# Copying the values of a local attention from PSUM: on ScalarE, or on VectorE between the clipped norms and the rotation of the queries

## The chip, the cores and the metric

The kernel runs on one core of a Trainium2 chip. A core has TensorE (PE), VectorE (DVE), ScalarE (ACT), GpSimd (POOL) and SyncE (SP), which here only issues transfers. Each engine works through its own queue in order and is held up only by waits on semaphores. The metric is the device time of one execution in microseconds (us), the median over runs.

## The reference

The program is one gated block on 64 sequences of 64 tokens of 128 channels: a cross attention of 16 heads, then two layers of a local transformer. The change lies in the attention of these two layers. Cut to that:

```python
def _layer(x, wqkv, qs, ksc, wo, lg, lb, w1, b1, w2, b2):
    h = shift_token(x)
    q, k, v = jnp.split(h @ wqkv, 3, axis=-1)        # to 8 heads of 64
    q = l2norm(q) * qs
    k = l2norm(k) * ksc
    q, k = rotary_xpos(q, k)
    o = local_attention(q, k, v)                     # softmax(q k) v in windows of 64
    x = x + o @ wo
    ...                                              # LayerNorm, gated MLP, residual
for l in range(2):
    x = _layer(x, ...)
x = x + jnp.tanh(g_ffn[0]) * x_ffn
```

The values `v` need neither norm nor rotation. After their product they only have to get from PSUM into SBUF, in fp32, to be weights of the product with the probabilities.

## The kernel before

The cross attention takes about the first half of the time. Then come, twice, an attention phase of 32 tiles and a MLP phase of 8 groups. One attention tile holds two sequences, so 128 rows of tokens on the 128 partitions. The order of the work is written out by hand: each engine has a function `att_tile(need, t, s4)`, which `att_loop` calls for t = -1 to 31, with tiles 8 to 27 in a hardware loop of four tiles a turn. `drain` then holds the last steps. `need(semaphore, count)` is the only thing that joins the engines.

Within one call for tile t the engines work on tiles of different age. This is a software pipeline:

- PE: query product of t (L558), output product of t-5 (L566), value product of t-1 (L558, into bank 2), key product of t (L558), transposes of the probabilities of t-4 (L578), mask of t-2 (L586), transpose of the input of t+1 (L648), scores of t-2 (L595), values times probabilities of t-4 (L612, into bank 2 again), transposes of the scaled queries and keys of t-1 (L621). L621 waits for the scaled keys from POOL and for the low half of the input, `hTl`, from DVE.
- ACT: queries and keys out of PSUM (L873), first guess of the inverse norms by a logarithm (L879) and an exponential (L882), **values out of bank 2 (L887)**, transposed probabilities out (L892), high part of the input (L921), squares of queries (L925) and keys (L927), outputs out of bank 2 (L897), eight exponentials of the scores (L904).
- DVE: reciprocal of the sums (L1197), sums of squares (L1202), residual (L1207), clipped norms (L1211), rotation products of the queries and then of the keys (L1192 twice), low part of the input (L1246), maxima of the scores (L1216), sums of exponentials (L1226).
- POOL: normalised probabilities (L1476), four short steps that refine the inverse norms (L1481 to L1487), scaled keys (L1491), bias of the exponentials from the maxima (L1471), rotation sums of queries and keys (L1508 twice).
- SP: the half of the values that the other 64 partitions need is copied by DMA from `V` to `VX` (L337), then the next shifted input tile is loaded (L329 to L331).

The semaphores that the change touches: `v` (value product done, from PE), `o` (product with the probabilities done, which makes the old `V` slot free) and `ve` (values in SBUF), on which SP's copy and PE's L612 wait. Bank 2 is shared between the value product and L612, so L612 of a tile waits for the values of that tile's t-1 to be out. `V` has four slots.

Of the kernel before, what the change touches and what calls it, by code (L numbers as in the profile page):

```python
# [9 lines left out]
ACT = mybir.ActivationFunctionType  # L10
# [24 lines left out]
def valid(i, n):  # L35

    return not isinstance(i, int) or 0 <= i < n
# [71 lines left out]
def build(nc, x, ctx_t, mask, g_x, g_f, wq, wkv, wout, bout, g_media, b_media, g_latent, b_latent,  # L109
# [4 lines left out]
    with stack:  # L114
        stack.enter_context(nc.allow_non_contiguous_dma(reason="parameters that lie one to a partition"))

        def sb(name, shape, dt=fp32):
            return stack.enter_context(nc.sbuf_tensor(name, shape, dt))

        def sem(name):  # L120
            return stack.enter_context(nc.semaphore(name))
# [50 lines left out]
        V = sb("V", [P, 4, FH, DH])  # L172
# [61 lines left out]
        ve = sb("ve", [P, GROUP])  # L234
# [8 lines left out]
        bank = [banks[:, i, :] for i in range(8)]  # L243
# [46 lines left out]
        A = {k: sem(v) for k, v in label.items()}  # L290
# [466 lines left out]
        def _(act):  # L757
# [112 lines left out]
            def qkT_out(need, j):  # L870
                need(A["f"], j + 1)
                need(A["s"], j)
                act.activation(FT[:, :, :], banks[:, 3:5, :].rearrange("p a n -> p (a n)"),  # L873
                               ACT.Copy).then_inc(A["fe"], 1)
# [6 lines left out]
                need(A["sc"], j - 1)  # L881
                act.activation(rn[:, slot, :], rl[:, :], ACT.Exp, scale=-0.5).then_inc(A["y0"], 1)  # L882

            def values_out(need, j, sj):
                need(A["v"], j + 1)
                need(A["o"], j - 3)
                act.activation(V[:, sj, :, :], bank[2][:, :], ACT.Copy).then_inc(A["ve"], 1)  # L887

            def probsT_out_f(need, j, bk):
                need(A["pt"], j + 1)  # L890
                need(A["o"], j)
                act.activation(PTf[:, :, :], bank[bk][:, :], ACT.Copy).then_inc(A["pte"], 1)  # L892
# [16 lines left out]
            def att_tile(need, t, s4):  # L909
                p, q = s4 % 2, 1 - s4 % 2  # L910
                if valid(t - 2, pairs):
                    qkT_out(need, t - 2)
                if valid(t - 1, pairs):
                    norms_inverse(need, t - 1, q)
                    values_out(need, t - 1, (s4 - 1) % 4)
                if valid(t - 4, pairs):
                    probsT_out_f(need, t - 4, 7)
                if valid(t + 1, pairs):
                    need(A["h"], t + 2)
                    need(A["v"], t)  # L920
                    act.activation(hTh[:, q, :], bank[4][:, 0:P], ACT.Copy).then_inc(A["he"], 1)  # L921
                if valid(t, pairs):
                    need(A["rot"], t + 1)
                    need(A["ssd"], t)
                    act.activation(sq[:, 0:8, :], bank[0][:, :], ACT.Square).then_inc(A["sqd"], 1)  # L925
                    need(A["rotk"], t + 1)
                    act.activation(sq[:, 8:16, :], bank[1][:, :], ACT.Square).then_inc(A["sqk"], 1)  # L927
                if valid(t - 4, pairs):
                    outT_out(need, t - 4)
                if valid(t - 2, pairs):  # L930
                    exps_f(need, t - 2, p)
# [30 lines left out]
            def layer(lay):  # L962
                need = mlp_need(act, lay * groups, lay * (3 * groups))

                def lead_in(att_need, t):
                    if t == 5:
                        mlp_weights_high(lay)

                def drain(att_need):
                    n = pairs  # L970
                    qkT_out(att_need, n - 2)
                    norms_inverse(att_need, n - 1, 1)
                    values_out(att_need, n - 1, 3)
                    probsT_out_f(att_need, n - 4, 7)
                    att_need(A["res"], GROUP)
                    att_need(A["rot"], n)
                    att_need(A["sqd"], n)
                    mlp_unshifted(need, 0)
                    outT_out(att_need, n - 4)
                    exps_f(att_need, n - 2, 0)  # L980
                    qkT_out(att_need, n - 1)
                    probsT_out_f(att_need, n - 3, 7)
                    outT_out(att_need, n - 3)
                    exps_f(att_need, n - 1, 1)
                    probsT_out_f(att_need, n - 2, 3)
                    mlp_unshifted(need, 1)
                    act.wait_ge(s_rt, lay * 2 + 2)
                    mlp_transposed_out(need, 0)
                    outT_out(att_need, n - 2)
                    probsT_out_f(att_need, n - 1, 4)  # L990
                    outT_out(att_need, n - 1)

                act.preload_act_table_set("natural_log_exp_and_others")
                att_loop(act, att_tile, lay * pairs, pairs, lead_in, drain)
                mlp_loop(act, mlp_group, need, groups)

# [5 lines left out]
        def _(dve):  # L1002
# [192 lines left out]
            def sums_inverse(need, j, slot):  # L1195
                need(A["su"], j + 1)
                dve.reciprocal(fr[:, slot, :, :], fs[:, slot, :, :]).then_inc(A["r"], 1)  # L1197
# [11 lines left out]
            def norms_clipped(need, j, slot):  # L1209
                need(A["ssd"], j + 1)  # L1210
                dve.tensor_reduce(ss[:, slot, :], ssc[:, slot, :, :], AX.X, ALU.max).then_inc(A["cl"], 1)  # L1211

            def maxima(need, j, slot, with_bias):
                need(A["s"], j + 1)
                sv = banks[:, 5:7, 0:256].rearrange("p e (c k) -> p e c k", c=4)
                dve.tensor_reduce(fm[:, slot, :, :].rearrange("p c e -> p e c"), sv, AX.X, ALU.max,  # L1216
                                  negate=True).then_inc(A["m"], 1)
                if with_bias:
                    need(A["nw"], 4 * j + 4, 4)
                    need(A["m"], j + 1)  # L1220
                    dve.tensor_tensor(fb[:, slot, :, :], fm[:, slot, :, :],
                                      rn[:, slot, 0:8].rearrange("p (c e) -> p c e", e=2), ALU.mult).then_inc(A["bi"], 1)
# [5 lines left out]
            def att_tile(need, t, s4):  # L1228
                p, q = s4 % 2, 1 - s4 % 2
                if valid(t - 4, pairs):  # L1230
                    sums_inverse(need, t - 4, p)
                if valid(t - 1, pairs):
                    squares_summed(need, t - 1, q)
                if valid(t - 5, pairs):
                    residual(need, t - 5)
                if valid(t - 1, pairs):
                    norms_clipped(need, t - 1, q)
                if valid(t, pairs):
                    need(A["qd"], t + 1)
                    need(A["ad"], t - 1)  # L1240
                    rotated(0, p).then_inc(A["rot"], 1)
                    need(A["qk"], t + 1)
                    rotated(1, p).then_inc(A["rotk"], 1)
                if valid(t + 1, pairs):
                    need(A["he"], t + 2)
                    dve.tensor_tensor(hTl[:, q, :], bank[4][:, 0:P], hTh[:, q, :].bitcast(fp32),  # L1246
                                      ALU.subtract).then_inc(A["hl"], 1)
                if valid(t - 2, pairs):
                    maxima(need, t - 2, p, False)
                if valid(t - 3, pairs):  # L1250
                    exps_summed(need, t - 3, q)
# [58 lines left out]
            with dve.Fori(0, LAYERS) as lay:  # L1310
# [3 lines left out]
                need = mlp_need(dve, gi, gi3)  # L1314
# [16 lines left out]
                def drain(att_need):  # L1331
                    n = pairs
                    squares_summed(att_need, n - 1, 1)
                    norms_clipped(att_need, n - 1, 1)
                    sums_inverse(att_need, n - 4, 0)
                    residual(att_need, n - 5)
                    maxima(att_need, n - 2, 0, True)
                    exps_summed(att_need, n - 3, 1)
                    sums_inverse(att_need, n - 3, 1)
                    mlp_stats(need, 0)  # L1340
                    residual(att_need, n - 4)
                    exps_summed(att_need, n - 2, 0)
                    sums_inverse(att_need, n - 2, 0)
                    maxima(att_need, n - 1, 1, True)
                    mlp_normed(need, 0)
                    residual(att_need, n - 3)
                    exps_summed(att_need, n - 1, 1)
                    sums_inverse(att_need, n - 1, 1)
                    mlp_split(need, 0)
                    residual(att_need, n - 2)  # L1350
                    mlp_stats(need, 1)
                    residual(att_need, n - 1)
# [257 lines left out]
```

## Time and profile before

| | us |
|---|---|
| median of 3 runs (1132.27 to 1136.23) | 1135.1 |
| the profiled execution, its own time | 1132.97 |
| its span in the trace | 1130.9 |
| first and last value copy L887 | 531.6 and 1040.3 |

| engine | busy us | share of the span |
|---|---|---|
| PE | 1056.2 | 93% |
| ACT | 883.3 | 78% |
| DVE | 861.7 | 76% |
| POOL | 686.2 | 61% |

The granted TensorE clock of the profiled execution was 0.991 on the mean. Shares over the whole span mix phases with different limits, so the rows below are of the attention phase alone. There a row of a timeline is: start, duration, engine, line, operation, output from input, count, and in brackets how long the engine had been idle before it and what ended that. A row of the waits is: who waited, for whom, total us, times, longest. The row of the windows is: start and end, length, then busy us and instructions of PE, PEld (weight loads), DVE, ACT and POOL, then clock, DMA share and GB/s. A row of a line's summary gives the duration in ns as least, median and most.

### The profile page before, as it was taken

The page shows a single profiled execution, that of the slowest core. Times are in us where ns is not written, and L with a number is a line of the kernel's source. Part 1 is how long each engine was busy: PE and PEld are TensorE (multiplying, and loading weights), DVE is VectorE, ACT ScalarE, POOL GpSimd, SP SyncE. Part 2 cuts the span into 40 slices and gives each one's busy share as a digit, 9 for nine tenths or more (in the row PEclk, how much of TensorE's full clock was granted, in tenths as well). Part 3 has the DMA queues.
Part 4 walks back from the last instruction along what each step waited for, and adds up shares of the span by engine and source line. Part 5 has one row for each costly group of instructions (what it writes and reads, how often), then busy time and mean ns, then how long its engine had stood idle before and what let it go on. Part 6 is the DMA issues. An engine that isn't in the chain of part 4 may idle for free.

```text
span 1130.9 us, 32636 instructions
## 1 busy us (share of the span) xinstructions
PE 1056.2 (93%) x10680; PEld 941.1 (83%) x10680; DVE 861.7 (76%) x2120; ACT 883.3 (78%) x2695; POOL 686.2 (61%) x980
## 2 busy tenths in 40 slices
PE   6899999999999999987899999979969999999897
PEld 6799999999999999985688888868747888888786
DVE  4677777787787778667778788868777878886696
ACT  2788888888888888873899999963348999998532
POOL 4555555556555555435888888831258888887144
PEclk9999999999999999998999999999999999999999
DMA  9500000000010000001111111110011111110001
GB/s 198 118 1 2 2 1 0 0 0 0 0 42 2 0 0 0 1 1 33 31 30 34 29 28 29 29 46 5 1 46 29 34 29 28 30 32 22 1 19 56
DMA packets 75055, 27.99 MB, mean 25 GB/s; under 512 B 56883, under 2 KB 72925, under 8 KB 74846
## 3 DMA queue, kind: packets, MB, share of 16 engines
q1 hardware_dynamic: 73244, 26.53, 10.1%
q8 instruction: 44, 0.72, 0.3%
q10 hardware_dynamic: 1730, 0.43, 0.2%
q14 instruction: 37, 0.30, 0.1%
HBM read 12.30 MB, written 2.10 MB: 13 GB/s over the span
## 4 chain that ended last, share of the span: by engine, by line
PE 46%; POOL 22%; ACT 12%; issue 10%; DVE 7%; ACTq 1%; POOLq 1%; DVEq 0%
PE bank L478 7%; PE bank L505 6%; PE bank L460 6%; PE bank L680 6%; PE bank L494 5%; POOL XC L1508 4%; ACT Pr L822 4%; POOL qr L1508 4%; POOL Pf L1476 4%; PE bank L469 3%; ACT Pf L904 3%; PE bank L702 2%; POOL XC L1491 2%; PE bank L558 2%; DVE mx L1044 2%
## 5 line engine op out<-in xcount | busy, mean ns | idle before, releaser
L1453 POOL TENSOR_TENSOR Pr<-Pr,rc 128x512 f32<-128x512 f32 x128 | 133.2, 1040 | 146.9 <-DVE rc L1048 146.9
L822 ACT ACTIVATE Pr<-bank,mx 128x128 f32<-128x128 f32 x512 | 180.5, 369 | 9.8 <-DVE mx L1044 9.6
L904 ACT ACTIVATE Pf<-bank,fb,rn 128x64 f32<-128x64 f32 x512 | 157.9, 422 | 2.7 <-POOL fb L1471 2.7
L558 PE MATMUL bank<-Whl,hTh 128*128 128x512 f32 x384 | 133.5, 429 | 6.8 <-DVE hTl L1246 6.8
L478 PE MATMUL bank<-KT,QP 128*128 128x128 f32 x1024 | 135.2, 275 | 0.4 <-ACT Pr L822 0.4
L805 ACT ACTIVATE QP<-bank 128x512 f32<-128x512 f32 x128 | 76.6, 599 | 64.3 <-PE bank L460 64.2
L478 PEld LDWEIGHTS bank<-KT,QP 128*128 128x128 f32 x1024 | 125.7, 191 | 0.9 <-ACT Pr L822 0.6
L1096 DVE TENSOR_TENSOR PTl<-bank,PTh 128x512 fp32r<-128x512 f32 x128 | 88.5, 692 | 37.8 <-ACT PTh L810 37.4
L822 ACT ACTIVATION_READ_ACCUMULATOR Pr<-bank,mx 128x1 f32 x512 | 107.0, 209 | 0.0
L1508 POOL TENSOR_TENSOR XC<-XC 128x512 f32<-128x512 f32 x64 | 80.7, 1281 | 22.9 <-DVE XC L1192 22.7
L952 ACT ACTIVATE QP<-bank,b1g 128x512 f32<-128x512 f32 (+1 forms) x48 | 32.9, 686 | 74.4 <-PE bank L680 74.4
L1073 DVE TENSOR_TENSOR Yl<-bank,Yh 128x512 fp32r<-128x512 f32 x128 | 87.1, 680 | 1.0 <-ACT Yh L830 1.0
L1044 DVE TENSOR_REDUCE mx<-bank 128x4 f32<-128x512 f32 x128 | 87.3, 682 | 0.1
L460 PE MATMUL bank<-KLh,Ah 128*128 128x256 f32 x256 | 83.1, 325 | 1.9 <-DVE KLl L1066 1.9
L469 PE MATMUL bank<-ident,Pr 128*128 128x128 f32 x512 | 78.6, 276 | 6.6 <-POOL Pr L1453 5.9
L830 ACT ACTIVATE Yh<-bank 128x512 fp32r<-128x512 f32 x128 | 79.8, 624 | 1.3 <-PE bank L494 1.1
L1508 POOL TENSOR_TENSOR qr<-QP 128x512 f32<-128x512 f32 x64 | 80.6, 1280 | 0.0
L810 ACT ACTIVATE PTh<-bank 128x512 fp32r<-128x512 f32 x128 | 78.5, 613 | 1.9 <-PE bank L469 1.9
L1192 DVE TENSOR_TENSOR XC<-bank,RT 128x1024 f32<-128x1024 f32 x64 | 75.8, 1218 | 5.1 <-PE bank L558 5.0
L612 PE MATMUL bank<-YT,V 64*64 64x64 f32 x1024 | 74.1, 221 | 4.4 <-ACT YT L892 3.5
L558 PEld LDWEIGHTS bank<-Whl,hTh 128*128 128x128 f32 x384 | 65.5, 196 | 15.3 <-DVE hTl L1246 8.4
L1202 DVE TENSOR_REDUCE ssc<-XC 128x16 f32<-128x1024 f32 x64 | 76.2, 1191 | 2.3 <-ACT XC L927 1.9
(178 smaller groups left out, 3452.0 us busy)
## 6 DMA issues: line engine op xcount, KB each, us to landing
VX<-V SPq DMA_DIRECT2D x128, 64.0 KB, 2.2
yc<-XC SPq DMA_DIRECT2D x64, 32.0 KB
yc<-XC SPq DMA_DIRECT2D x128, 15.8 KB
XC<-in_ctx SPq DMA_DIRECT2D x1, 1664.0 KB, 23.4
XC<-in_x SPq DMA_DIRECT2D x1, 1664.0 KB, 25.5
out<-XC SPq DMA_DIRECT2D x3, 512.0 KB, 3.2
QP<-in_L_xattn_Wkv SPq DMA_DIRECT2D x1, 1024.0 KB, 7.5
XC<-in_L_ffn_wqkv SPq DMA_DIRECT2D x2, 512.0 KB, 3.7
```

Of the source, the lines that this page charges most:

```text
L460: last = nc.tensor.matmul(bank[bk][:, i * 256:(i + 1) * 256], l[:, 8 * hh + 2 * c + i, :], r[:, sp2, :, :], start=(k == 0), stop=(k == 2))
L469: last = nc.tensor.transpose(bank[PT_BANK][:, i * P:(i + 1) * P], Pr[:, u4, i, :], ident[:, :])
L478: nc.tensor.matmul(bank[S_BANK[u % 2]][:, i * P:(i + 1) * P], QP[:, hh, b4, 2 * i:2 * i + 2, :], KT[:, 2 * sp2 + b4 // 2, b4 % 2, :], star ...
L558: last = nc.tensor.matmul(bank[bk][:, :], l[:, slot, :], r[:, col:col + 512], start=(k == 0), stop=(k == 2))
L822: last = act.activation(Pr[:, u4, i, :], sv[:, i, :], ACT.Exp, bias=mx[:, u4, i:i + 1], accum_out=sm[:, u4, i:i + 1])
L830: act.activation(Yh[:, hh, :, b4 * SEQ:(b4 + 1) * SEQ], src, ACT.Copy).then_inc(s_Ye, 1)
L904: last = act.activation(Pf[:, slot, c, e, :], bank[5 + e][:, c * SEQ:(c + 1) * SEQ], ACT.Exp, bias=fb[:, slot, c, e:e + 1], scale=rn[:, sl ...
L1044: dve.tensor_reduce(mx[:, uu, :], sv, AX.X, ALU.max, negate=True).then_inc(s_max, 1)
L1073: dve.tensor_tensor(Yl[:, hh, :, c], src, Yh[:, hh, :, c].bitcast(fp32), ALU.subtract).then_inc(s_Yl, 1)
L1096: dve.tensor_tensor(PTl[:, uu % 2, :], bank[PT_BANK][:, :], PTh[:, uu % 2, :].bitcast(fp32), ALU.subtract).then_inc(s_PTl, 1)
L1453: pool.tensor_tensor(Pr[:, b4, :, :], Pr[:, b4, :, :], rc[:, b4, :, None].to_broadcast([P, 4, KEYS]), ALU.mult).then_inc(s_pn, 1)
L1508: last = pool.tensor_tensor(qr[p][:, w, :, :].rearrange("p h (s d) -> p h s d", s=2), cos, sin, ALU.add)
```

## The change

`values_out` goes from ACT's list to DVE's. In each tile it stood on ACT behind the exponential of the norms and ahead of the transposed probabilities; now it stands on DVE behind the clipped norms and ahead of the rotation of the queries. It waits for the same two semaphores and raises the same one. In the drain it stands in the same way behind the clipped norms.

```diff
@@ scalar
-            def values_out(need, j, sj):
-                need(A["v"], j + 1)
-                need(A["o"], j - 3)
-                act.activation(V[:, sj, :, :], bank[2][:, :], ACT.Copy).then_inc(A["ve"], 1)
-
             def probsT_out_f(need, j, bk):
@@ scalar, att_tile
                     norms_inverse(need, t - 1, q)
-                    values_out(need, t - 1, (s4 - 1) % 4)
@@ scalar, drain
                     norms_inverse(att_need, n - 1, 1)
-                    values_out(att_need, n - 1, 3)
@@ vector
+            def values_out(need, j, sj):
+                need(A["v"], j + 1)
+                need(A["o"], j - 3)
+                dve.tensor_copy(V[:, sj, :, :], bank[2][:, :]).then_inc(A["ve"], 1)
+
@@ vector, att_tile
                     norms_clipped(need, t - 1, q)
+                    values_out(need, t - 1, (s4 - 1) % 4)
                 if valid(t, pairs):
                     need(A["qd"], t + 1)
                     need(A["ad"], t - 1)
                     rotated(0, p).then_inc(A["rot"], 1)
@@ vector, drain
                     norms_clipped(att_need, n - 1, 1)
+                    values_out(att_need, n - 1, 3)
                     sums_inverse(att_need, n - 4, 0)
```

ACT's queue in one tile of the steady part, before (L887 is the value copy) and after (L887 is now what was L892, the transposed probabilities):

```order
L873 ACTIVATE YT<-bank 128x1024
L879 ACTIVATE rl<-ss 128x16
L882 ACTIVATE rn<-rl 128x16
L887 ACTIVATE V<-bank 128x512
L892 ACTIVATE YT<-bank 128x512
```

```order
L873 ACTIVATE YT<-bank 128x1024
L879 ACTIVATE rl<-ss 128x16
L882 ACTIVATE rn<-rl 128x16
L887 ACTIVATE YT<-bank 128x512
L54 REGISTER_ALU
```

The value copy is gone and nothing else has moved on ACT. DVE's queue in one tile of the steady part, before, from the sums of squares to the sums of the exponentials:

```order
L1202 TENSOR_REDUCE ssc<-XC 128x16
L1207 TENSOR_TENSOR XC<-bank,XC 128x128
L1211 TENSOR_REDUCE ss<-ssc 128x16
L1192 TENSOR_TENSOR QP<-bank,RT 128x1024 x2
L54 REGISTER_ALU
L1246 TENSOR_TENSOR hTl<-bank,hTh 128x128
L1216 TENSOR_REDUCE fm<-bank 128x2x4
L1226 TENSOR_REDUCE fs<-Pf 128x8
```

The same place after, where the line numbers are 7 lower for L1195 to L1204 and L1185, and L1245, L1214 and L1224 stand for L1246, L1216 and L1226:

```order
L1195 TENSOR_REDUCE ssc<-XC 128x16
L1200 TENSOR_TENSOR XC<-bank,XC 128x128
L1204 TENSOR_REDUCE ss<-ssc 128x16
L1209 COPY V<-bank 128x512
L1185 TENSOR_TENSOR XC<-bank,RT 128x1024 x2
L54 REGISTER_ALU
L1245 TENSOR_TENSOR hTl<-bank,hTh 128x128
L1214 TENSOR_REDUCE fm<-bank 128x2x4
L1224 TENSOR_REDUCE fs<-Pf 128x8
```

The copy L1209 stands ahead of both rotations, of `hTl` and of the maxima. DVE's queue in the drain, after:

```order
L1195 TENSOR_REDUCE ssc<-XC 128x16
L1204 TENSOR_REDUCE ss<-ssc 128x16
L1209 COPY V<-bank 128x512
L1190 RECIPROCAL fr<-fs 128x8
L1200 TENSOR_TENSOR XC<-bank,XC 128x128
```

Here the reciprocal of the sums, which before followed the clipped norms directly, stands behind the copy. PE's, POOL's and SP's lists are the same as before.

## Rows read from the trace of the kernel before

**Rows 1.** Windows view: busy time from a value copy to the fourth after it
```profile
598.29:624.88 26.59, 25.99 (x386) 22.81 (x385) 21.58 (x37) 25.48 (x70) 22.33 (x36) 1.00 0.13 30
```

**Rows 2.** Waits, 600 to 700 us
```profile
DVE XC L1207 <- PE bank L566: 18.1, 15, 1.3
...
ACT YT L897 <- PE bank L612: 3.8, 15, 0.4
```

**Rows 3.** Timeline of ACT: value copies of every second tile
```profile
618.24 0.58 ACT L887 ACTIVATE V<-bank 128x512 f32<-128x512 f32 x1
...
631.41 0.60 ACT L887 ACTIVATE V<-bank 128x512 f32<-128x512 f32 x1
```

**Rows 4.** Timeline of ACT in one tile
```profile
621.24 2.46 ACT L904 ACTIVATE Pf<-bank,fb,rn 128x64 f32<-128x64 f32 x8
...
624.46 0.27 ACT L879 ACTIVATE rl<-ss 128x16 f32<-128x16 f32 x1
...
624.88 0.58 ACT L887 ACTIVATE V<-bank 128x512 f32<-128x512 f32 x1
625.35 0.60 ACT L892 ACTIVATE YT<-bank 128x512 f32<-128x512 f32 x1
...
627.28 0.60 ACT L897 ACTIVATE YT<-bank 128x512 f32<-128x512 f32 x1 [0.18 <-PE bank L612]
```

**Rows 5.** Timeline of PE: probabilities' transposes, then into the next tile
```profile
624.72 0.60 PE L578 MATMUL bank<-ident,Pf 128*128 128x128 f32 x4
...
627.45 1.09 PE L621 MATMUL bank<-ident,XC 128*128 128x128 f32 x8 [0.20 <-POOL XC L1491]
628.29 0.71 PE L558 MATMUL bank<-Whl,hTh 128*128 128x512 f32 x2
...
629.87 0.70 PE L558 MATMUL bank<-Whl,hTh 128*128 128x512 f32 x2
630.41 0.40 PE L558 MATMUL bank<-Whl,hTl 128*128 128x512 f32 x1
```

**Rows 6.** Timeline of POOL: first norm step and scaled keys
```profile
625.04 0.22 POOL L1481 TENSOR_TENSOR rt<-rn 128x16 f32<-128x16 f32 x1 [0.73 <-ACT rn L882]
...
626.24 1.04 POOL L1491 TENSOR_TENSOR XC<-XC,rn 128x512 f32<-128x512 f32 x1
```

**Rows 7.** Timeline of DVE: rotations, low part, maxima, next residual
```profile
623.95 2.34 DVE L1192 TENSOR_TENSOR QP<-bank,RT 128x1024 f32<-128x1024 f32 x2
626.21 0.28 DVE L1246 TENSOR_TENSOR hTl<-bank,hTh 128x128 fp32r<-128x128 f32 x1
626.41 0.68 DVE L1216 TENSOR_REDUCE fm<-bank 128x8 f32<-128x512 f32 x1
...
630.29 0.29 DVE L1207 TENSOR_TENSOR XC<-bank,XC 128x128 f32 x1 [1.11 <-PE bank L566]
...
630.61 2.36 DVE L1192 TENSOR_TENSOR XC<-bank,RT 128x1024 f32<-128x1024 f32 x2
```

**Rows 8.** Timelines of DVE, POOL and ACT: maxima to exponentials, bare
```profile
538.91 0.68 DVE L1216 TENSOR_REDUCE fm<-bank 128x8 f32<-128x512 f32 x1
...
539.67 0.20 POOL L1471 TENSOR_TENSOR fb<-fm,rn 128x8 f32<-128x8 f32 x1 [0.50 <-DVE fm L1216]
...
539.91 2.48 ACT L904 ACTIVATE Pf<-bank,fb,rn 128x64 f32<-128x64 f32 x8 [0.48 <-POOL fb L1471]
```

**Rows 9.** Summary of L1102, a copy from PSUM on DVE
```profile
L1102 DVE COPY YT<-bank x3: 690/691/692, 7.7 to 12.9; 128x512 f32<-128x512 f32 x3
```

**Rows 10.** Timelines of DVE, PE, POOL: lead-in and drain of the first layer
```profile
532.87 1.22 DVE L1192 TENSOR_TENSOR QP<-bank,RT 128x1024 f32<-128x1024 f32 x1 [1.26 <-PE bank L558]
...
735.93 0.40 PE L558 MATMUL bank<-Whl,hTl 128*128 128x512 f32 x1
...
736.19 1.05 POOL L1476 TENSOR_TENSOR Pf<-Pf,fr 128x512 f32<-128x512 f32 x1
...
737.38 0.63 PE L578 MATMUL bank<-ident,Pf 128*128 128x128 f32 x4 [1.05 <-POOL Pf L1476]
```

## Prediction, made before the changed kernel was run

> **What bounds the kernel now.** I read four views, in this order. First the busy shares of the attention phase alone. Four tiles take 26.59 us, from one value copy to the fourth after it, so 6.65 us a tile, with PE busy 25.99, ACT 25.48, POOL 22.33 and DVE 21.58 us [rows 1]. By that ACT is full (96%) and DVE has room (81%). Then the waits. Over 15 tiles ACT waited 3.8 us in all, 0.25 a tile, and for one thing: PE's product of values and probabilities, L612. DVE waited 18.1 us, 1.2 a tile, all of it ahead of the residual L1207 for PE's output product L566 [rows 2]. An engine that waits for PE in every tile doesn't set the pace alone, so a third view is needed: the timelines of the four engines over one tile, to find the loop that closes. Last, the two ends of a phase.
>
> The hardware loop turns every fourth tile. Two tiles without a turn, from copy to copy, take 631.41 - 618.24 = 13.17 us [rows 3]. The four take 26.59 [rows 1], so a pair with the turn takes 13.42. I leave the 0.25 of the turn as it is and argue with 13.17.
>
> The pace comes from a loop over two tiles: PE's L621 (the transposes of scaled queries and keys), through PE's list to L612 of that tile, to ACT's L897, the exponentials L904, L873, the norms L879 and L882, POOL's steps and its scaled keys L1491, and back to L621. The reader can see it close: ACT's L897 waits 0.18 for L612 [rows 4], and PE's L621 waits 0.20 for L1491 [rows 5]. **The value copy is not in this loop.** On ACT it stands behind the exponential of the norms that POOL waits for, at 624.88, and ahead of L892 at 625.35 [rows 4].
>
> **What the change removes.** 64 copies leave ACT. Each holds the queue for 625.35 - 624.88 = 0.47 us [rows 4]. What comes next is L892, which also needs PE's L578; that one ends at 624.72 + 0.60 = 625.32 [rows 5], 0.03 before L892 starts. So L892 cannot start earlier, and the 0.47 turn into a wait for PE. I take the gain as 0. Its bounds: nothing is lost by it, and the most it could give is what PE idles, (26.59 - 25.99) / 4 = 0.15 us a tile [rows 1].
>
> **What it adds.** 64 copies of 128x512 fp32 from PSUM on DVE. The trace has three such, of 0.69 us each [rows 9]. A following instruction starts before the busy time before it is over: L1246 is busy 0.28 and L1216 starts 0.20 after it [rows 7]. I take 0.69 - 0.09 = 0.60 in the queue. The bounds are 0.47, what the same copy takes of ACT's queue [rows 4], and 0.69.
>
> The row says 0.08 of overlap. The Trainium skill (VectorE: DVE Perf Modes, The DRAIN you can't avoid) says that after every VectorE operation the next one does not start until the pipe is empty, with a copy of 693 ns as its case; it adds that an instruction that is not held starts earlier. By its strict form a copy would hold the queue for its whole busy time, 0.09 more, and the total would be some 2.5 us higher.
>
> **The wait that comes with it.** The copy needs the value product of the same tile. That starts at 629.87 and ends at 630.41 + 0.40 = 630.81 [rows 5], while DVE reaches the place at 630.61 [rows 7]. With a handoff of 0.10 (0.04 and 0.08 in rows 8, 0.14 from 737.24 to 737.38 in rows 10) the copy starts at 630.91, 1.04 after the product's start, having waited 0.30. So the rotation of the queries, which started at 630.61, starts at 631.51: 0.90 later in every tile. Queued behind it are the rotation of the keys, `hTl` (for which PE's L621 waits), the maxima (for which POOL's bias and then ACT's exponentials wait) and ACT's squares. DVE's idle time of 1.2 us ahead of L1207 [rows 2] shrinks, but it stands ahead of the delayed work, not behind it: it doesn't shield the maxima.
>
> **The loop that results**, over two tiles, from start to start:
>
> - bias L1471 to exponentials 539.91 - 539.67 = 0.24 [rows 8]
> - exponentials to L879, 624.46 - 621.24 = 3.22 [rows 4]
> - L879 to POOL's first step, 625.04 - 624.46 = 0.58 [rows 4, 6]
> - to L1491 1.20 [rows 6]; to PE's L621, 627.45 - 626.24 = 1.21 [rows 5, 6]
> - L621 to the query product 0.84, to the value product 1.58 [rows 5]
> - value product to copy 1.04, copy 0.60 (above)
> - rotations to maxima, 626.41 - 623.95 = 2.46 [rows 7]
> - maxima to bias, 539.67 - 538.91 = 0.76 [rows 8]
>
> Sum 13.73 us for two tiles. Without the change the steps from value product to rotation are not there; instead the query product at 628.29 leads to L1207 at 630.29 and the rotation at 630.61, which is 2.32 in place of 1.58 + 1.04 + 0.60 = 3.22. The same loop has been 12.83, so 0.34 below the 13.17 that the other one takes, and out of sight. Now it is 13.73 - 13.17 = 0.56 above it: 0.28 us a tile.
>
> A second new loop closes within one tile: value product, copy, rotations, `hTl`, L621, query product, value product. That is 1.04 + 0.60 + (626.21 - 623.95) + 0.28 + a handoff of 0.10 + 0.84 + 1.58 = 6.70 us against 6.585. It is below 6.865, but by itself it would still cost 0.11 a tile.
>
> **The sum.** The steady part has some 27 tiles a layer. 54 x 0.28 = 15.1 us. In the lead-in DVE's second rotation is the one that waits, from 1.26 us down as the pipeline fills [rows 10]; the copy delays the first rotation, and through `hTl` PE, by about 0.5 us in each of some three tiles: 1.5 a layer. In the drain the copy stands ahead of the reciprocal. It can start at 735.93 + 0.40 + 0.04 = 736.37 [rows 10], so the reciprocal follows at 736.97 and POOL's L1476 at about 737.2 instead of 736.19; PE's L578 already waited 1.05 us for it [rows 10]. That is 1.0 a layer. Ends: 2 x 2.5 = 5 us. PE's, POOL's and SP's lists do not change. `V` gets ready no later in relation to PE than now (1.04 + 0.69 = 1.73 us after the value product's start; ACT's copy ends at 631.41 + 0.60 = 632.01 [rows 3], 2.14 after the start at 629.87 [rows 5]), and its four slots leave SP's copy three tiles, so I cost that at nothing; if it were late, L612 would wait, which the last rival covers.
>
> 15.1 + 5 = 20.1. The profiled execution took 1132.97 us itself (span 1130.9, 2.1 around it), so 1153.1. That execution lies 2.1 below the median of the three runs, 1135.1, from which the same sum gives 1155.2. I forecast **1154 us**.
>
> **The rivals.**
>
> 1. *The fullest engine is relieved, and the time falls.* ACT is busy in 96% of the stretch and DVE in 81% [rows 1]; if ACT's queue sets the pace, 0.47 us a tile come free, of which PE can take 0.15: 54 x 0.15 = 8 us, 1127. For it: the busy shares. Against it: ACT waits for L612 in each tile [rows 2], and L892 is bound by L578 within 0.03 us. Chance 3%. This is what the Trainium skill's advice would give (Perfetto Trace Analysis, Identifying the Most-Contended Engine): the engine with the highest occupancy is the most contended and is to be relieved first. The shares of this trace would send one there; its waits would not.
> 2. *DVE's idle time takes the copy.* 0.60 + 0.30 fits into 1.2 us a tile, and if what follows the rotations had slack of 0.9, the tile would stay at 6.65: within 3 us of 1135. Against it: the bias goes straight on to ACT, with 0.34 of slack over two tiles, and the loop within one tile is over 6.585 by itself. Chance 4%.
> 3. *Only the loop within one tile binds*, because the one over two is overrated (a shorter copy of 0.47, a handoff of 0.04, something on ACT that moves up). 54 x 0.11 = 6 and 3 at the ends: 1144. Chance 11%.
> 4. *Slower still.* Copy 0.69, handoff 0.14 and a transfer or POOL late behind the bias (its two rotation sums and L1476 stand behind it, and L578 on PE waits for L1476): 0.36 to 0.5 a tile, 1160 to 1167. It decides from the point at which L578 waits for POOL in every tile. Chance 12%.
>
> Forecast 70%.
>
> **How the numbers follow.** The forecast's own range, from the bounds of the copy (0.47 to 0.69) and the handoff (0.04 to 0.14): 13.73 - 0.19 and + 0.13 give 0.19 to 0.35 a tile, so 10 to 19 us, and 3 to 7 at the ends: 1148 to 1161. The range for 8 in 10 takes in most of rival 3 and the lower part of rival 4: 1142 to 1162. A measurement of this kernel can tell 0.3%, 3.4 us, from no change. Faster by more than that: rival 1, 3%. Within: rival 2, 4%. Slower: the rest, 93%.
>
> **What the profile after would show.** Right: value copies of 0.69 us on DVE, 64, in front of each a wait of some 0.3 us for PE's L558 in most tiles; the residual's wait down from 1.2 to about 0.6; ACT's L892 (L887 after) waiting about 0.5 for L578; POOL's bias waiting for the maxima and ACT's exponentials for the bias in most tiles; a tile of 6.93 instead of 6.65; PE's idle time up by 0.28 a tile. Wrong: if the exponentials don't wait for the bias; if the copy never waits for the value product; if ACT's freed time does not show as waits; or if the tile is at 6.65.

## The result, and the profile after

The changed kernel takes 1151.1 us at the median of 4 runs (1149.69 to 1153.17), the kernel before 1133.68 (1131.38 to 1136.23). The ratio is 1.0157 with a 95% interval of 1.014 to 1.0173: slower by about 17.5 us. The forecast was 1154, with a range of 1142 to 1162.

The page of the changed kernel, its span and the busy time of each engine over the whole span:

```profile
span 1148.7 us, 32636 instructions
PE 1065.5 (93%) x10680; PEld 939.2 (82%) x10680; DVE 901.1 (78%) x2184; ACT 861.3 (75%) x2631; POOL 687.9 (60%) x980
```

ACT lost 22 us of busy time and DVE gained 39, and neither of these numbers is the 17.5. The windows view, from one value copy to the fourth after it, answers to [rows 1] (start and end, length, then PE, PEld, DVE, ACT, POOL):

```profile
598.31:625.86 27.55, 26.53 (x385) 22.42 (x384) 24.22 (x40) 24.17 (x65) 22.68 (x37) 1.00 0.13 29
```

Four tiles take 27.55 us in place of 26.59, 6.89 a tile in place of 6.65. ACT and DVE are now evenly loaded (24.17 and 24.22), which looks better on a page than 25.48 and 21.58, and is slower. Over 23 tiles, from the residual of tile 3 to that of tile 26 in the first layer, the changed kernel takes 735.35 - 576.96 = 158.39 us, 6.887 a tile; the kernel before takes 6.640 over the same tiles. The second layer gives 6.885 and 6.638. I call this the pace; it repeats between the layers of one kernel within 0.015, far better than the whole time does, and the experiments are read by it.

The value copy in the changed kernel, in the summary of its line:

```profile
L1209 DVE COPY V<-bank x64: 691/692/694, 528.9 to 1055.9; 128x512 f32<-128x512 f32 x64
...
  PE bank L558: 24.4, 64
```

64 copies of 0.69 us, each of them after a wait for the value product, 24.4 us in all. The waits of the stretch from 600 to 700 us answer to [rows 2]:

```profile
POOL fb L1471 <- DVE fm L1214: 8.5, 15, 0.6
DVE XC L1200 <- PE bank L566: 8.5, 14, 0.9
ACT YT L887 <- PE bank L578: 7.6, 15, 0.7
POOL rt L1481 <- ACT rn L882: 5.8, 14, 0.6
PEld bank L578 <- issue: 4.8, 10, 0.6
ACT XC L921 <- DVE QP L1185: 2.7, 7, 0.5
DVE V L1209 <- PE bank L558: 2.7, 14, 0.2
...
PEld bank L578 <- POOL Pf L1476: 2.1, 4, 0.6
PEld bank L621 <- DVE hTl L1245: 2.1, 7, 0.4
```

New are POOL's wait for the maxima, in every tile and 0.57 us long; ACT's wait of 0.5 us for the transposed probabilities, which is the time that the copy freed; PE's weight loads of L578, idle mostly for a reason that the trace does not name (`issue`) and four times for POOL's L1476, and of L621, for `hTl`; and ACT's squares of the keys, L921, waiting for the rotation. DVE's wait for the output product has shrunk from 1.2 to 0.6. The timeline of DVE in one tile answers to [rows 7]:

```profile
625.29 0.29 DVE L1200 TENSOR_TENSOR XC<-bank,XC 128x128 f32 x1 [0.63 <-PE bank L566]
...
625.86 0.69 DVE L1209 COPY V<-bank 128x512 f32<-128x512 f32 x1 [0.19 <-PE bank L558]
626.47 2.35 DVE L1185 TENSOR_TENSOR QP<-bank,RT 128x1024 f32<-128x1024 f32 x2
...
628.93 0.68 DVE L1214 TENSOR_REDUCE fm<-bank 128x8 f32<-128x512 f32 x1
```

From residual to rotation it is now 626.47 - 625.29 = 1.18 us, where before it was 0.32 [rows 7]: the rotation is 0.86 later. The copy holds the queue for 0.61. Behind DVE stand POOL and ACT (timelines, same tile):

```profile
629.69 0.20 POOL L1471 TENSOR_TENSOR fb<-fm,rn 128x8 f32<-128x8 f32 x1 [0.59 <-DVE fm L1214]
...
632.34 1.04 POOL L1476 TENSOR_TENSOR Pf<-Pf,fr 128x512 f32<-128x512 f32 x1
```
```profile
628.85 0.60 ACT L921 ACTIVATE XC<-bank 128x512 f32<-128x512 f32 x1 [0.28 <-DVE QP L1185]
629.34 0.59 ACT L892 ACTIVATE YT<-bank 128x512 f32<-128x512 f32 x1
629.93 2.47 ACT L899 ACTIVATE Pf<-bank,fb,rn 128x64 f32<-128x64 f32 x8
```

POOL's bias waits 0.59 for the maxima and ends at 629.89; ACT's exponentials start 0.04 later. ACT itself would have been free about 0.1 before that, since L892 holds its queue for 0.49. So the exponentials do hang on the bias, but only just: no wait of theirs is listed, and ACT's own list has been pushed nearly as far by the rotation of the keys, through L921.

### The profile page after: what moved, and what is told of

Its sections match the earlier page's. It is cut to its first block, busy times and chain, and to the rows that moved or that the text cites. A ratio compares the mean times of both kernels' runs of the same rounds, so it can differ in the third digit from the quotient of the medians.

```text
span 1148.7 us, 32636 instructions
## 1 busy us (share of the span) xinstructions
PE 1065.5 (93%) x10680; PEld 939.2 (82%) x10680; DVE 901.1 (78%) x2184; ACT 861.3 (75%) x2631; POOL 687.9 (60%) x980
## 2 busy tenths in 40 slices
DMA packets 75055, 27.99 MB, mean 24 GB/s; under 512 B 56883, under 2 KB 72925, under 8 KB 74846
## 4 chain that ended last, share of the span: by engine, by line
PE 45%; POOL 23%; ACT 11%; issue 11%; DVE 8%; ACTq 1%; POOLq 1%; DVEq 0%
PE bank L478 7%; PE bank L505 6%; PE bank L460 6%; PE bank L680 5%; PE bank L494 5%; POOL XC L1508 5%; POOL qr L1508 5%; ACT Pr L822 4%; POOL Pf L1476 4%; PE bank L469 3%; PE bank L702 2%; POOL XC L1491 2%; POOL qr L1491 2%; DVE mx L1037 2%; ACT Pf L899 2%
## 5 line engine op out<-in xcount | busy, mean ns | idle before, releaser
L612 PE MATMUL bank<-YT,V 64*64 64x64 f32 x1024 | 75.1, 222 | 4.3 <-issue 2.0
L558 PE MATMUL bank<-Whl,hTl 128*128 128x512 f32 x192 | 78.0, 406 | 0.0
L1195 DVE TENSOR_REDUCE ssc<-XC 128x16 f32<-128x1024 f32 x64 | 76.2, 1191 | 2.3 <-ACT XC L921 1.9
```

The lines of the kernel that those rows point to most:

```text
L558: last = nc.tensor.matmul(bank[bk][:, :], l[:, slot, :], r[:, col:col + 512], start=(k == 0), stop=(k == 2))
```

## The experiments

Times are medians, beside the kernel before on the same chip. The pace is that of the steady part, mean of both layers, from the one profiled execution of each kernel; before 6.639, changed 6.886.

| kernel | us | before, same chip | ratio (95%) | pace |
|---|---|---|---|---|
| stand-in on DVE, no wait | 1137.29 | 1131.7 | 1.0046 (1.0029 to 1.0063) | 6.709 |
| stand-in on DVE, waits | 1150.33 | 1131.7 | 1.016 (1.0142 to 1.0177) | 6.855 |
| copy between the rotations | 1140.39 | 1131.7 | 1.0076 (1.0057 to 1.0094) | 6.734 |
| half a copy | 1146.7 | 1132.93 | 1.0126 (1.0105 to 1.0147) | 6.748 |
| shorter rotation sums | 1148.51 | 1132.93 | 1.0137 (1.0118 to 1.0156) | 6.837 |
| six exponentials | 1146.34 | 1132.93 | 1.0123 (1.0104 to 1.0143) | 6.866 |
| both of these | 1138.57 | 1132.72 | 1.0053 (1.0032 to 1.0074) | 6.643 |
| outputs on DVE, values on ACT | 1118.68 | 1131.7 | 0.989 (0.9871 to 0.9909) | 6.448 |
| outputs and values on DVE | 1154.27 | 1132.93 | 1.0197 (1.0175 to 1.0219) | 6.902 |
| copy behind the maxima | 1218.92 (one run) | 1132.72 | | 8.146 |

The theory is that of the prediction: the value copy costs by the delay that it puts on the rotations and all behind them, in loops that run over two tiles, and ACT's freed time is worth nothing.

**Does the delay alone do it, without the relief of ACT and without the wait?** The kernel before, with a reduction of equal length on DVE at the copy's place:

```diff
+            def standin():
+                dve.tensor_reduce(spare[:, 0:8], Wo[:, :, :].rearrange("p c (a d) -> p (c a) d", a=2), AX.X, ALU.max)
...
                     norms_clipped(need, t - 1, q)
+                    standin()
```

> The values stay on ACT. On DVE, at the place of the copy, stands a reduction of a weight tile in SBUF of the same length (128x512, about 0.68 us, 0.60 in the queue) that waits for nothing; its result is not used. Theory (loops): what counts is by how much the rotations and all behind them on DVE are delayed, less the slack of 0.34 us that this loop has over two tiles. The delay is 0.60 in place of 0.79 (0.60 + a wait of 0.19), so (0.60 - 0.34) / 2 = 0.13 at most and 0.10 with the loop within POOL and PE: 0.10 to 0.13 a tile x 54 = 5 to 7 us, and 1 to 3 at the ends: 1140 to 1144. Rival (all of DVE's added time is paid): 0.60/0.79 of the 17.4 us: 1147. Rival (the idle time of DVE takes it): 1134.

1137.29 us against 1131.7, 5.6 slower, with a pace 0.07 above the kernel before. The theory had 0.10 to 0.13 a tile and 6 to 10 us in all, so both lie just below its low end: the slack was somewhat larger than the 0.34 us for two tiles that I had taken. DVE was busy 0.6 us more in each tile, and 0.07 of it was paid. Both rivals fall.

**The same with the wait.** One line more:

```diff
-            def standin():
+            def standin(need, j):
+                need(A["v"], j + 1)
                 dve.tensor_reduce(spare[:, 0:8], ...
```

> As the stand-in before, but it also waits for the value product, so DVE is delayed as in the changed kernel, while the copy of the values stays on ACT and still takes 0.47 us of ACT's queue a tile. Theory (ACT's freed time is worth nothing): as the changed kernel, 1149 to 1152. Rival (the freed time gave back part of the loss): slower than the changed kernel, by up to 0.1 to 0.15 a tile, 1156 to 1160. Rival (it is the read of PSUM by DVE that costs, which here is missing): near 1134 to 1144.

1150.33, ratio 1.016; the changed kernel has 1.0157. Here ACT still copies the values, and nothing is read from PSUM on DVE. DVE's timeline, first without the wait, then with it:

```profile
624.22 0.29 DVE L1208 TENSOR_TENSOR XC<-bank,XC 128x128 f32 x1 [0.63 <-PE bank L567]
...
624.52 0.68 DVE L1215 TENSOR_REDUCE spare<-Wo 128x8 f32<-128x512 f32 x1
625.12 2.34 DVE L1193 TENSOR_TENSOR QP<-bank,RT 128x1024 f32<-128x1024 f32 x2
```
```profile
620.83 0.29 DVE L1208 TENSOR_TENSOR XC<-bank,XC 128x128 f32 x1 [0.58 <-PE bank L567]
...
621.41 0.69 DVE L1216 TENSOR_REDUCE spare<-Wo 128x8 f32<-128x512 f32 x1 [0.20 <-PE bank L559]
622.01 2.35 DVE L1193 TENSOR_TENSOR XC<-bank,RT 128x1024 f32<-128x1024 f32 x2
```

From residual to rotation it is 0.90 in the first and 1.18 in the second, as in the changed kernel. The last 0.28 us of delay cost 0.146 a tile, half of themselves; the first 0.58 cost 0.07, because most of them went into the slack. This settles two things. ACT's relief of 0.47 us a tile is worth nothing: with and without it the ratio is 1.016, and the pace is even 0.03 a tile lower where ACT still copies (6.855 against 6.886; why was not looked into). And it is not the read of PSUM by DVE: that rival had this kernel near 1134 to 1144.

**Another place for the copy.** Between the rotation of the queries and that of the keys the value product is already done:

```diff
                     rotated(0, p).then_inc(A["rot"], 1)
+                    if valid(t - 1, pairs):
+                        values_out(need, t - 1, (s4 - 1) % 4)
                     need(A["qk"], t + 1)
```

> As the changed kernel, but the copy stands between the rotation of the queries and that of the keys. The value product is done by then, so there is no wait; the rotation of the queries is on time and all behind it is late by 0.60. Theory (loops): as the stand-in without a wait, about 0.10 to 0.13 a tile, 1140 to 1144. Rival (the copy's time itself is paid wherever it stands on DVE): 1147 to 1151.

1140.39, 8.7 above the kernel before, and a pace 0.095 above it. The time lies within the 6 to 10 us of the theory, the pace just below its 0.10. The same copy on the same engine, one instruction later, costs half of what it costs in the changed kernel. The rival, that the copy's length is paid wherever it stands, falls.

**How much of a microsecond is paid?** The changed kernel with half the copy:

```diff
-                dve.tensor_copy(V[:, sj, :, :], bank[2][:, :]).then_inc(A["ve"], 1)
+                dve.tensor_copy(V[:, sj, 0:4, :], bank[2][:, 0:256]).then_inc(A["ve"], 1)
```

> As the changed kernel, but DVE copies only half of the values (four of eight heads, 128x256; the other half of the tile holds zeros); ACT copies none. The copy is shorter by about 0.27 us (a 128x256 copy out of PSUM takes 0.42 in this trace, the full one 0.69); the wait for the value product stays. Theory (the loop that DVE's copy lengthens runs over two tiles): half of it comes back, 0.13 a tile x 54 = 7, so about 10 to 11 us over the kernel before in place of 17.5. Rival (a loop within one tile binds): all of it comes back, 0.27 x 54 = 14, so 2 to 4 us over the kernel before.

The copy is busy 0.42 in place of 0.69, 0.27 less, and the pace is 6.886 - 6.748 = 0.138 lower: one half, to the precision of the pace, as with the 0.28 us between the two stand-ins. That is what a loop over two tiles gives. The time, 13.8 us above the kernel before, is 3 to 4 more than I had for it; the steady part gave what it should (54 x 0.138 = 7.5). In the traces the two attention phases together are 11.4 us longer than before, near what was expected; the rest lies behind each of them, where the stretches (from the last residual to the next first rotation, and from the last residual to the end) take 72.93 and 72.26 us in place of 71.48 and 70.72. This kernel also clears the tile of the values once in each layer, in 1.77 us ahead of the first rotation, which would account for the first of these; in the second the granted clock is 0.98 in place of 1.00.

**Which path behind the delayed maxima binds?** The prediction followed the one through the exponentials. But PE waits for the normalised probabilities too. First POOL's path alone is cut, then ACT's, then both:

```diff
...
+                        h = slice(4, 8) if w == 0 else slice(0, 8)
...
-                        last = pool.tensor_tensor(qr[p][:, w, :, :]...
+                        last = pool.tensor_tensor(qr[p][:, w, h, :]...
```
```diff
                 for e in range(2):
-                    for c in range(4):
-                        last = act.activation(Pf[:, slot, c, e, :], bank[5 + e][:, c * SEQ:(c + 1) * SEQ], ACT.Exp,
+                    for c, d in ((0, 1), (1, 2), (2, 4)):
+                        last = act.activation(Pf[:, slot, c:d, e, :],
+                                              bank[5 + e][:, c * SEQ:d * SEQ].rearrange("p (c k) -> p c k", k=SEQ), ACT.Exp,
```

> As the changed kernel, but POOL adds only four of the eight heads of the rotated queries (the others keep old data), which makes its two rotation sums shorter by about 0.6 us a tile. That takes 0.6 from the path bias, rotation sums, L1476, PE's L578, and nothing from the path bias, exponentials, norms, scaled keys, L621. Theory of the prediction (the loop through the exponentials binds, 13.73): no change against the changed kernel, within 1.5 us. Rival (the loop through L1476 and L578 binds, since PE waits there): 0.1 to 0.15 a tile less, 5 to 8 us below the changed kernel.

Pace 0.049 lower than the changed kernel, some 2 us by the ratios: more than the "no change" of the one theory, less than the rival's 5 to 8. Neither was right as it stood. In the waits from 600 to 700 us PE's weight load of L621 now stands for `hTl` in 11 of 15 tiles, 5.9 us in all.

> As the changed kernel, but the exponentials of a tile are six instructions in place of eight (two heads share the bias and scale of one of them), which saves about 0.45 us of ACT's queue a tile. Theory of the prediction (loop through the exponentials): it falls from 13.73 by 0.45 for two tiles, until the loop through L1476 and L578 binds, which the rows of the changed kernel put at 13.68 or a little less: 0.03 to 0.2 a tile less, 2 to 10 us below the changed kernel. Rival (the loop through L1476 and L578 binds): no change, within 1.5 us.

Pace 0.020 lower; the ratio is 1.0123 against 1.0157, about 4 us. The time lies in the theory's 2 to 10 us, but the 1 us of the steady part is less than its least, so in the pace, again, neither. The rest came from the ends: from the residual of tile 26 to the last it is 27.2 us in both layers, in place of 28.7 and 28.8. Some 0.9 of these 1.5 us go with the clock and not with the six exponentials (an estimate). The granted clock of these stretches is 1.00 here and 0.94 in the changed kernel, and the stand-in that waits took 27.80 us for the same stretch in the layer where it was 1.00 and 28.67 in the one where it was 0.94.

> As the changed kernel, with both cuts at once: POOL adds four of eight heads of the rotated queries (the others keep old data), and two heads share the bias and scale of an exponential, so that there are six. Alone the first took 0.05 us a tile and the second 0.02. Theory (two loops of nearly the same length, through the exponentials and through L1476 and L578, so that cutting one leaves the other): both cuts take much more than their sum of 0.07: a tile at 6.70 to 6.78 in place of 6.89, where the loop within one tile through hTl (6.70) takes over: 54 x 0.11 to 0.19, with the ends 7 to 12 us below the changed kernel, 1138 to 1144. Rival (a third loop that is in both, within one tile, already sets 6.84): 0.07 or less a tile, 1145 to 1148.

Pace 6.643: 0.243 lower than the changed kernel, against 0.049 + 0.020 for the two cuts alone. So there are two loops of nearly the same length behind the delayed maxima, and either one holds the pace when the other is cut. The pace is then that of the kernel before. Both cuts shorten paths that the kernel before has too, and no run has them without the change, so that an equal pace does not show that nothing of the steady loss is left. The time is 5.9 us above the kernel before at an equal pace, which is an estimate of what the ends of the phases cost; the granted clock has a share in it, as the part on the ends shows below. One thing went beyond the theory: the loop within one tile through `hTl`, which I had put at 6.70 without the turn of the hardware loop, did not stop the pace at 6.64 with it. In the kernel that has only POOL's path cut, the timeline of ACT shows how the rotation of the keys comes into the loop through the exponentials: ACT's squares of the keys wait half a microsecond for the rotation.

```profile
622.66 0.60 ACT L921 ACTIVATE XC<-bank 128x512 f32<-128x512 f32 x1 [0.53 <-DVE XC L1185]
623.16 0.59 ACT L892 ACTIVATE YT<-bank 128x512 f32<-128x512 f32 x1
623.74 2.47 ACT L899 ACTIVATE Pf<-bank,fb,rn 128x64 f32<-128x64 f32 x8
```

With the 0.49 us that L892 holds the queue, ACT is free at 623.65, 0.09 before the exponentials start. The way by the keys' rotation and L921 is thus nearly as long as the way by the bias.

**The copy in DVE's idle time.** Behind the maxima, with a wait of PE's value product for the copy before it:

```diff
@@ PE, value product
+                need(A["ve"], j)
@@ vector, att_tile
                     norms_clipped(need, t - 1, q)
-                    values_out(need, t - 1, (s4 - 1) % 4)
...
                     maxima(need, t - 2, p, False)
+                if valid(t - 1, pairs):
+                    values_out(need, t - 1, (s4 - 1) % 4)
```

> As the changed kernel, but the copy of the values stands on DVE behind the maxima, ahead of the sums of the exponentials, next to DVE's idle time; so the rotations, hTl and the maxima are on time. PE's value product also waits for the copy of the tile before. Theory: now PE's L612 waits for the copy in the shared bank 2, and the maxima, which need the scores just ahead of L612, put the copy about 1.3 us behind L612's place; L612, the outputs, the exponentials, L621 follow late: 1.2 to 1.4 us a tile, 1195 to 1210. Rival (DVE's idle time takes the copy): 1134.

1218.92 in one run, some 86 us above the kernel before, and 8.15 us a tile. The timeline of PE shows the reason that was expected (L613 is what was L612):

```profile
619.05 0.24 PE L613 MATMUL bank<-YT,V 64*64 64x64 f32 x1 [1.58 <-DVE V L1210]
```

The mechanism is the theory's, the size is not: 1.5 us a tile in place of 1.2 to 1.4. DVE then waits 2.1 us for PE in a tile, where it waited 1.2 in the kernel before. Its idle time was not a stock for the copy to use up: here it grew, because the copy slowed PE.

**The other copy out of bank 2.** The theory says that the outputs (L897), not the values, are in the loop that sets the pace before. So they are moved, and the values stay:

```diff
@@ scalar
-            def outT_out(need, j):
-                need(A["o"], j + 1)
-                need(A["wo"], j)
-                act.activation(OTf[:, :, :], bank[2][:, :], ACT.Copy).then_inc(A["ote"], 1)
@@ vector
+            def outT_out(need, j):
+                need(A["o"], j + 1)
+                need(A["wo"], j)
+                dve.tensor_copy(OTf[:, :, :], bank[2][:, :]).then_inc(A["ote"], 1)
...
                     exps_summed(need, t - 3, q)
+                if valid(t - 4, pairs):
+                    outT_out(need, t - 4)
```

In the drain the four last output copies stand on DVE behind the sums of n-3, the maxima of n-1, the reciprocal of n-1 and the statistics of group 1.

> The values stay on ACT. In place of them the outputs (the other copy out of bank 2, L897) go from ACT to DVE, behind the sums of the exponentials, where DVE's idle time is next. This copy is in the loop over two tiles that sets the pace before: L612, L897, exponentials. Theory (loops): ACT no longer waits for L612 ahead of the exponentials and starts them 0.3 to 0.4 us earlier, DVE's 0.60 goes into its idle 1.2; a tile of 6.38 to 6.45 in place of 6.65 (PE's own list is near 6.3 without a turn): 54 x 0.2 = 11 us, 1121 to 1127. Rival (PE is the bound, 97.7% busy): within 3 us of 1134. Rival (each copy that goes from ACT to DVE costs as this one did): 1145 to 1151.

1118.68 us, ratio 0.989 (0.9871 to 0.9909): 13 us faster than the kernel before, and by the ratios some 30 faster than the changed one. The pace is 6.448, 0.19 less, which over 54 tiles is 10 of the 13 us. The pace is at the upper end of the 6.38 to 6.45 of the theory, the gain at the upper end of its 7 to 13 us, and both rivals fall. DVE, ACT and the windows from 600 to 700 us:

```profile
623.93 0.68 DVE L1220 TENSOR_REDUCE fs<-Pf 128x8 f32<-128x512 f32 x1
624.52 0.68 DVE L1216 COPY YT<-bank 128x512 f32<-128x512 f32 x1
625.12 0.19 DVE L1186 RECIPROCAL fr<-fs 128x8 f32<-128x8 f32 x1
...
626.97 0.29 DVE L1196 TENSOR_TENSOR XC<-bank,XC 128x128 f32 x1 [0.56 <-PE bank L566]
```
```profile
624.34 2.48 ACT L899 ACTIVATE Pf<-bank,fb,rn 128x64 f32<-128x64 f32 x8 [0.31 <-POOL fb L1471]
```
```profile
600.00:700.00 100.00, 99.59 (x1466) 87.88 (x1466) 90.04 (x155) 92.05 (x249) 86.61 (x140) 1.00 0.13 30
```

The copy starts without a wait and the idle time ahead of the residual falls from 1.2 to 0.56, with no loss. ACT's exponentials now wait for the bias and no longer for L612. PE is busy in 99.6% of the stretch, so little more is to be had from the order of the others. This copy has the same size, shape, bank and engines as the one of the change, and goes the same way from ACT to DVE.

**Both on DVE.**

> Values and outputs both on DVE: the value copy where the changed kernel has it, the output copy behind the sums of the exponentials. Theory (loops): the loop through DVE's value copy, 13.73 over two tiles, still binds, so the 12 us that the output copy on DVE gives to the kernel before are not to be had here; DVE's list is about 6.6 us a tile. 1148 to 1155 for a kernel before of 1134, so within 3 us of the changed kernel. Rival (effects of single moves add up): 17.5 - 12.5, 5 us over the kernel before.

1154.27, ratio 1.0197, pace 6.902: the pace is that of the changed kernel to 0.016, and the time by the ratios some 4 us above it, one more than expected. Its two attention phases are as long as those of the changed kernel in the traces (483.8 and 483.4 us), so the difference is not in them. The gains of single moves don't add: as long as the value copy delays the rotations, the loops behind them hold the pace. Its waits show the path of the prediction bare, since ACT has less to do (600 to 700 us):

```profile
POOL fb L1471 <- DVE fm L1203: 9.1, 15, 0.7
...
ACT Pf L894 <- POOL fb L1471: 7.2, 15, 0.5
```

## Why the prediction was right, step by step, and where its steps missed

- *The value copy is not in the loop that sets the pace, so its removal from ACT gives nothing.* Shown by the stand-in that waits: ratio 1.016 with ACT's copy, 1.0157 without. The 0.47 us turned into ACT's wait of 0.5 for L578, as foreseen.
- *The copy holds DVE's queue for 0.60.* Measured 626.47 - 625.86 = 0.61, busy 0.69. The rotation starts 0.08 before the copy's busy time is over. By the strict form of the rule in the Trainium skill (VectorE: DVE Perf Modes, The DRAIN you can't avoid) it would have been 0.69, which this trace does not bear out.
- *The wait of 0.30 for the value product.* Measured 0.19. This term was too big: the handoff was taken as 0.10, while the copy started 0.97 after the product's start, not 1.04, and DVE arrived a little later. The rotation is 0.86 later in place of 0.90.
- *The loop over two tiles, 13.73 us.* Two tiles without a turn take 632.67 - 618.98 = 13.69 us from copy to copy. Of the forecast 0.28 a tile, 0.247 came. The turn of the hardware loop, which I left at 0.25 over four tiles, now shows as 27.55 - 2 x 13.69 = 0.17.
- *The exponentials wait for the bias in most tiles.* Missed, and the prediction had named it as a sign of being wrong: no such wait is listed in the steady part. They start 0.04 after the bias, but ACT was itself ready only 0.1 earlier, because the keys' squares were late by the same delay. I had costed the delay of the keys' rotation on ACT at nothing. That the bias's path and this one are nearly equally long is why the sum still held.
- *That one loop binds.* Missed. I took L578 waiting for POOL as the sign of a slower case (rival 4). It waits, though not named in every tile (four times at the weight load and three at the product in 15 tiles), and it is a second loop of nearly equal length, not an addition to the first. From the changed kernel's trace: value product 618.01, copy 618.98, bias 622.81, L1476 625.45, L578 626.64, next value product but one 631.69, which is 13.68. The cuts of either path show this, and that of both. The size came out because the two loops are nearly equal, which the prediction had not worked out: so far it was luck.
- *The loop within one tile, 6.70.* Put too high; the kernel with both cuts runs at 6.643.
- *The ends, 5 us.* Too small. The attention phases, from first rotation to last residual, took 9.8 and 10.7 us longer (230.91 and 231.92 before, 240.72 and 242.65 after), 20.5 in all, of which 54 x 0.247 = 13.3 are the pace and 7.2 the ends. The kernel with both cuts, at the old pace, gives 5.9 for the ends by its median. The term that was too small is the lead-in. From the first rotation to the residual of tile 3 it took 53.63 and 55.51 us in place of 51.24 and 51.25, 6.7 more, of which at most 2.0 are the pace; 3 were forecast. The drain, from the residual of tile 26 to the last, took 28.70 and 28.79 in place of 26.96 and 27.99, 2.5 more for 2 forecast. The prediction did not reckon with the clock. In the lead-ins the granted clock was 0.90 and 0.89 on the mean, before 0.93 and 0.95; in the drains 0.94 in both, before 1.00 and 0.94. At an equal 0.94 the drain is 0.8 longer; a fall to 0.94 by itself makes it about 1 us longer (26.96 and 27.99 in the kernel before). How much of the 7.2 us the change brings by itself and how much the clock is open. In the drain the reciprocal did wait behind the copy, and PE's L578 waited 2.10 in place of 1.05 [rows 10]:

```profile
742.05 0.69 DVE L1209 COPY V<-bank 128x512 f32<-128x512 f32 x1 [0.53 <-PE bank L558]
742.66 0.19 DVE L1190 RECIPROCAL fr<-fs 128x8 f32<-128x8 f32 x1
```
```profile
742.93 1.04 POOL L1476 TENSOR_TENSOR Pf<-Pf,fr 128x512 f32<-128x512 f32 x1 [0.59 <-DVE fr L1190]
```
```profile
744.12 0.63 PE L578 MATMUL bank<-ident,Pf 128*128 128x128 f32 x4 [2.10 <-POOL Pf L1476]
```

- *The total.* 20.1 us were forecast for the attention phases and 20.5 came, with the pace 1.8 too big and the ends 2.2 too small. That the sum is so near is luck: two errors cancel. The profiled execution is only 17.6 us longer, because its attention phase began 2.5 us earlier (first rotation at 523.33 against 525.87). The change does not touch what lies ahead of it, and in the profiles of the experiments this moment lies between 524.3 and 526.4. I take it as scatter of the first phase; what causes it was not looked into.
- *The rival of the fullest engine.* ACT was at 96% in the stretch and DVE at 81% [rows 1]. To relieve ACT of this copy made the kernel 17.5 us slower, and to relieve it of the other one 13 us faster. The advice in the Trainium skill (Perfetto Trace Analysis, Identifying the Most-Contended Engine) is to optimise the engine of highest occupancy first. Here it would have led to a gain or to a loss, by which of two like instructions was taken; the traces bear it out only together with the chain of waits.

## What to carry to other kernels

When the engines hand tiles around in a loop, what an instruction costs on another engine is the delay that it puts on what is queued behind it, less the slack of the loops through there, divided by the tiles that the loop spans; its own length and the busy shares say little. Put a moved copy directly ahead of the engine's idle time and after its source is ready, but not behind the point at which another engine needs its result or the bank that it frees, and move the one for whose result the waiting engine waits. Where a stall is shared by two paths, shortening one of them shows little (here 0.049 and 0.020 us a tile, and 0.243 for both): cut both in one experiment before a path is called free.

## What the runs showed of the hardware that I had not expected

The steady pace of a hand-ordered pipeline repeats far better than the whole time: within 0.015 us of 6.9 between the two layers of each kernel, 0.2%, while the runs of one kernel spread over 1.5 to 7 us. Of each kernel one execution was profiled, so how well the pace repeats from one execution to the next is not shown, and a difference of 0.02 us a tile, as that of the six exponentials, is near what it can tell. The turn of the hardware loop every fourth tile costs 0.25 us over four tiles in the kernel before and 0.17 in the changed one.

The ends of the attention phases run in part at the lower of TensorE's two clock levels, and not alike each time. In the first drain of the changed kernel the granted clock was 1.00 from 744 to 745 us, 0.79 in the next, 0.50 (1.2 GHz) from 746 to 748, 0.51 from 748 to 749 and 1.00 (2.4 GHz) from 749; before that PE had stood idle for 2.10 us ahead of L578 at 744.12. With the same 2.10 us ahead of L578 at 745.07 the kernel with six exponentials kept 1.00 throughout. What decides between the two is not shown.
